# The last four tiles before the experts side by side, and all expert rows padded early

### Which function is being tuned?

```python
h = cat(tokens(x), txt); h = h + local_attention(layernorm(h))     # windows of 4, stride 2
u = layernorm(h)
y = u + attention(rms_norm(u, n1w))                                # 16 heads, 4 groups, causal
z = rms_norm(y, n2w)
topv, topi = top_k(z @ router_w + router_b, 2); w = softmax(topv)
moe = sum_k w[k] * (silu(z @ W1[topi[k]] + b1) * (z @ W2[topi[k]] + b2)) @ W3[topi[k]] + b3
out = h + y + moe
```

### What does the change do?

- The tiles 31 to 34, and the way back of tile 30, no longer use the shared banks one after the other: their transposes, projections and router products lie in seven banks (2, 3, 4, 5, 6, 7, 0), and several of them are in flight together.
- The six routing groups have other bounds; the choice of each is cut in four parts that stand ahead of a tile's step in VectorE's order; group 3 is chosen inside the loop, and groups 4 and 5 behind it.
- The whole of `xs_d` (39,680 rows) is filled with zero rows in 45 stores: three in each of twelve steps of the local attention, nine in the first causal groups. The eight stores at addresses read from the totals are gone.
- The expert numbers of the slots are written before the row addresses, and slot 0's weights are loaded upon them (`d_slot`), ahead of the rest of the address arithmetic.
- ScalarE and VectorE take slot 0's rows in after three of the eight pieces of its weights.

```diff
-GROUPS = ((0, 8), (8, 17), (17, 26), (26, 31), (31, 35))
-RING = 26
+GROUPS = ((0, 8), (8, 17), (17, 24), (24, 28), (28, 32), (32, 35))
+RING = 28
+FILLS = XROWS // (128 * ZR)
+def choose_at(n, part):
+    return GROUPS[n][1] + 1 + (part if n < 2 else part // 2)
+def place_at(n):
+    return choose_at(n, 3) + 1
...
 # SyncE
+            def fill(n):
+                lo = n * 128 * ZR
+                k = min(ZR, (XROWS - lo) // 128)
+                sp.dma_start(xs_d[lo:lo + 128 * k, :].rearrange("(p r) n -> p r n", p=128), zero[:, 0:k, :])\
+                  .then_inc(s_zeroed, 16)
...
-                    for n in range(SPARE * R // 128 // ZR):
...
-                if j == 12:
+                if 3 <= j < 15:
+                    for n in range(3):
+                        fill(3 * (j - 3) + n)
+                if j == 15:
...
+                if 2 * n + 36 <= FILLS:
+                    for k in range(2 * n + 36, min(2 * n + 38, FILLS + 1)):
+                        fill(k)
...
-            sp.wait_ge(d_pad, 1)
-            for e in range(E):
-                at = sp.value_load(spare_u[0:1, e:e + 1], min_val=0, max_val=E * CAP - R)
-                sp.dma_start(xs_d[bass.ds(at, R), :].rearrange("(p r) n -> p r n", p=128), zero[:, 0:R // 128, :])\
-                  .then_inc(s_pad, 16)
...
+            sp.wait_ge(d_slot, 1)
+            load_w12(0, 0)
             sp.wait_ge(d_exp, 1)
-            load_w12(0, 0)
...
-            sp.wait_ge(s_pad, 16 * E)
 # TensorE
-            for c in range(NGRP - 1, NT + 1):
-                c_turns(c)
-                c_products(c)
-            taken(NT)
-            places(len(GROUPS) - 1).then_inc(g_pre, 1)
+            z_turn(31, bank[2][:, 0:D])
+            z_turn(32, bank[2][:, D:2 * D]).then_inc(z_tr, 1)
+            z_turn(33, bank[3][:, 0:D])
+            z_back(30, bank[3][:, D:2 * D]).then_inc(z_tr, 1)
+            taken(NT - 5)
+            places(3, psB).then_inc(g_pre, 1)
+            pe.wait_ge(z_ev, 1)
+            z_project(bank[4][:, 0:D], at[0][:, 0:D]).then_inc(z_mm, 1)
+            z_project(bank[5][:, 0:D], at[0][:, D:2 * D]).then_inc(z_mm, 1)
+            pe.wait_ge(z_ev, 2)
+            z_project(bank[0][:, 0:D], at[1][:, 0:D]).then_inc(z_mm, 1)
+            z_route(bank[0][:, 256:256 + E], at[1][:, D:2 * D]).then_inc(z_rt, 1)
+            z_back(31, bank[6][:, 0:D])
+            z_back(32, bank[6][:, D:2 * D]).then_inc(z_tr, 1)
+            z_back(33, bank[7][:, 0:D]).then_inc(z_tr, 1)
...
+            z_turn(34, bank[2][:, 0:D]).then_inc(z_tr, 1)
...
 # GpSimd: when the roots of the next group are taken
-                    if n == len(GROUPS) - 2 and i == hi - 2:
+                    if n == 2 and i == lo + 3 or n in (3, 4) and i == lo:
                         scale(n + 1)
 # ScalarE and VectorE, slot 0
-            for p in range(WP):
+            for p in range(EARLY):
                 w12_high(0, 0, p)
             m_in(0, 0)
+            for p in range(EARLY, WP):
+                w12_high(0, 0, p)
 # VectorE
+            place_in(3, psB)
+            z_sum(31, bank[4][:, 0:D], 1)
...
+            z_sum(32, bank[5][:, 0:D], 2)
+            total(3)
+            weigh(3)
...
+            z_sum(33, bank[0][:, 0:D], 3)
+            for i in range(*GROUPS[3]):
+                c_norm(i)
+            choose(4, 0)
+            choose(4, 1)
+            z_sum(34, bank[4][:, 0:D], 4)
+            choose(4, 2)
+            choose(4, 3)
...
+            for part in range(4):
+                choose(5, part)
...
+            v.tensor_copy(eidx_u[:, :, 0:SIX - 1], eidx[:, 0:FULL].rearrange("p (a b) -> p a b", a=HALF))\
+             .then_inc(d_slot, 1)
```

More of the change, by code:

```diff
@@ L179, in quads_before, with norm_at @@
     return min(NGRP // 2, -(-(TAILS.index(c) + 1) * 128 // (4 * TR)))
+def choose_at(n, part):
+    return GROUPS[n][1] + 1 + (part if n < 2 else part // 2)
+def norm_at(i):
+    lo, hi = [g for g in GROUPS if g[0] <= i < g[1]][0]
+    return hi + 1 + (i - lo if hi < 17 else (i - lo) // 2)
+def place_at(n):
+    return choose_at(n, 3) + 1
 def ring(i):
@@ L385, in program @@
         c_st = [sem(f"c_st{s}") for s in range(2)]
+        z_tr, z_ev, z_mm, z_rt, z_pl = (sem(n) for n in ("z_tr", "z_ev", "z_mm", "z_rt", "z_pl"))
         lg = sb("lg", [128, NT, E])
@@ L422, in program @@
         row_u = sb("row_u", [1, HALF, SIX], U32)
-        spare_u = sb("spare_u", [1, E], U32)
-        d_exp, d_pad, d_ch = sem("d_exp"), sem("d_pad"), sem("d_ch")
-        s_pad = sem("s_pad")
+        d_exp, d_slot, d_ch = sem("d_exp"), sem("d_slot"), sem("d_ch")
         s_out = [sem(f"s_out{n}") for n in range(len(GROUPS))]
@@ L518, in _ @@
                     sp.dma_start(hu_d[LAST * 128:, :], hu[:, LAST].rearrange("p k n -> p (k n)")).then_inc(l_sl, 16)
+                if j == 1:
                     sp.wait_ge(s_fill, 1)
-                    for n in range(SPARE * R // 128 // ZR):
-                        lo = E * CAP + n * ZR * 128
-                        sp.dma_start(xs_d[lo:lo + ZR * 128, :].rearrange("(p r) n -> p r n", p=128),
-                                     zero[:]).then_inc(s_zeroed, 16)
-                if j == 12:
+                if 3 <= j < 15:
+                    for n in range(3):
+                        fill(3 * (j - 3) + n)
+                if j == 15:
                     sp.dma_start(out_f[ROWS:, :].rearrange("(p r) n -> p r n", p=128), zero[:, :, 0:D])\
@@ L574, in _ @@
                     load_b(n + 3, (n + 3) % 2)
+                if n == NGRP:
+                    store_r(NGRP // 2 - 1)
                 load_hu(n)
+                if 2 * n + 36 <= FILLS:
+                    for k in range(2 * n + 36, min(2 * n + 38, FILLS + 1)):
+                        fill(k)
+                if n == NT - 2:
+                    load_tail(TAILS[-1])
                 if n >= 2:
@@ L579, in _ @@
                     load_tail(n)
-                if n % 2 == 0 and 0 < n <= NGRP:
+                if n % 2 == 0 and 0 < n < NGRP:
                     store_r(n // 2 - 1)
-                if n == NGRP:
-                    load_tail(TAILS[-1])
             store_c(NT - 2)
             store_c(NT - 1)
-            sp.wait_ge(d_pad, 1)
-            for e in range(E):
-                at = sp.value_load(spare_u[0:1, e:e + 1], min_val=0, max_val=E * CAP - R)
-                sp.dma_start(xs_d[bass.ds(at, R), :].rearrange("(p r) n -> p r n", p=128), zero[:, 0:R // 128, :])\
-                  .then_inc(s_pad, 16)
             sp.wait_ge(c_res, NT)
@@ L630, in load_m @@
                 load_down(j, s)
+            sp.wait_ge(d_slot, 1)
+            load_w12(0, 0)
             sp.wait_ge(d_exp, 1)
-            load_w12(0, 0)
-            sp.wait_ge(s_zeroed, 16 * (1 + SPARE * R // 128 // ZR))
-            sp.wait_ge(s_pad, 16 * E)
+            sp.wait_ge(s_zeroed, 16 * (2 + FILLS))
             for n, (lo, hi) in enumerate(GROUPS):
@@ L872, in c_turns, with places @@
                 last.then_inc(c_tr, 1)
-            def places(n):
+            def places(n, ps):
                 lo, hi = GROUPS[n]
                 size = hi - lo
-                dst = psB[:, 288:288 + size * E]
+                dst = ps[:, 288:288 + size * E]
                 pe.wait_ge(g_om, n + 1)
@@ L905, in c_products @@
                                          start=(k == 0), stop=(k == KC - 1))
-                for n, (lo, hi) in enumerate(GROUPS[:-1]):
-                    if c == hi + 2:
-                        last = places(n)
+                for n in range(len(GROUPS) - 3):
+                    if c == place_at(n):
+                        last = places(n, psB)
                 last.then_inc(c_mm, 1)
@@ L957, in _, with z_turn @@
                 b_group(g)
-            for c in range(NGRP - 1, NT + 1):
-                c_turns(c)
-                c_products(c)
-            taken(NT)
-            places(len(GROUPS) - 1).then_inc(g_pre, 1)
+            def z_turn(i, dst):
+                g = PAIRS[i]
+                if g is not None:
+                    pe.wait_ge(b_on, 2 * (g + 1))
+                    turned = dst.rearrange("p (h m t) -> p h m t", h=2, m=2)
+                    for m in range(2):
+                        last = pe.transpose(turned[:, :, m, :], og[g % 4][:, m, :], ident[:])
+                    return last
+                pe.wait_ge(c_in, 16 * (TAILS.index(i) + 1))
+                return transposes(dst, ac)
@@ new lines, in z_back, with z_project, z_route @@
+            def z_back(i, dst):
+                pe.wait_ge(c_h2, i + 1)
+                return transposes(dst, img[:, ring(i), 0, 0:D])
+            def z_project(dst, src):
+                for k in range(KC):
+                    last = pe.matmul(dst, src[:, k * 128:(k + 1) * 128], wo_sb[:, k, :], start=(k == 0), stop=(k == KC - 1))
+                return last
+            def z_route(dst, src):
+                for k in range(KC):
```

(195 more changed lines are left out.)

### What did one profiled run look like?

How to read it: one execution, slowest core, us unless ns; L and a number is a source line. 1 busy time by engine, 2 the same in 40 slices (tenths; PEclk the granted TensorE clock), 3 DMA queues, 4 the chain that set the end, 5 groups by cost and what they waited for, 6 DMA issues and landing times.

```text
span 1522.9 us, 30410 instructions
## 1 busy us (share of the span) xinstructions
PE 1372.3 (90%) x10046; PEld 1249.1 (82%) x10046; DVE 1184.7 (78%) x2583; ACT 911.9 (60%) x2472; POOL 495.7 (33%) x614
## 2 busy tenths in 40 slices
PE   7799999855999999998519999999999999999997
PEld 4466666544888798887319999999999999999997
DVE  0399999994777877877348888788888888888885
ACT  2334444423666565655227787787777877777775
POOL 1367887773000310402431222212222222123222
PEclk9899999977999999998559999999999999999999
DMA  3413321223111221322385777786777767877773
GB/s 126 108 33 101 85 73 42 69 60 97 46 53 59 86 77 45 111 60 70 98 268 182 221 212 211 222 258 202 207 235 226 232 203 207 260 224 203 215 227 70
DMA packets 145227, 220.13 MB, mean 145 GB/s; under 512 B 24226, under 2 KB 105776, under 8 KB 145072
## 3 DMA queue, kind: packets, MB, share of 16 engines
q1 hardware_dynamic: 130624, 198.84, 40.9%
q0 software_dynamic: 14448, 19.35, 7.6%
HBM read 175.18 MB, written 42.96 MB: 143 GB/s over the span
## 4 chain that ended last, share of the span: by engine, by line
PE 66%; DVE 19%; ACT 3%; issue 3%; DMA 1%; POOL 1%; SPq 1%; POOLq 0%; DVEq 0%; ACTq 0%
PE bank L989 31%; PE bank L1017 14%; DVE mem L1573 4%; DVE mem L1548 3%; DVE sc L1552 3%; PE bank L804 3%; PE bank L826 3%; PE bank L900 2%; PE bank L814 2%; DVE mem L1578 2%; PE bank L783 2%; PE bank L981 1%; PE bank L767 1%; PE bank L788 1%; PE bank L851 1%
## 5 line engine op out<-in xcount | busy, mean ns | idle before, releaser
L989 PE MATMUL bank<-xmh,w12h 128*128 128x256 f32 (+1 forms) x1344 | 379.2, 282 | 4.3 <-DVE xml L1934 4.3
L989 PE MATMUL bank<-xmh,w12l 128*128 128x256 f32 (+1 forms) x1344 | 379.5, 282 | 0.0
L989 PE MATMUL bank<-xml,w12h 128*128 128x256 f32 (+1 forms) x1344 | 379.5, 282 | 0.0
L1486 POOL DMA_INDIRECT out_rows<-mem,idm x77 | 123.3, 1602 | 437.0 <-ACT mem L1339 398.8
L989 PEld LDWEIGHTS bank<-xmh,w12h 128*128 128x128 f32 x1344 | 259.1, 193 | 4.7 <-DVE xml L1934 4.7
L989 PEld LDWEIGHTS bank<-xmh,w12l 128*128 128x128 f32 x1344 | 259.0, 193 | 0.0
L989 PEld LDWEIGHTS bank<-xml,w12h 128*128 128x128 f32 x1344 | 259.0, 193 | 0.0
L1306 ACT ACTIVATE mem<-bank,mem 128x256 f32<-128x256 f32 (+1 forms) x336 | 153.0, 455 | 162.0 <-issue 107.0
L1958 DVE SCALAR_TENSOR_TENSOR mem<-bank,mem 128x256 f32<-128x256 f32 (+1 forms) x336 | 154.1, 458 | 111.1 <-ACT mem L1306 111.1
L1934 DVE TENSOR_TENSOR w12l<-w,w12h 128x512 fp32r<-128x512 f32 x336 | 218.1, 690 | 15.3 <-ACT w12h L1326 15.2
L1326 ACT CAST w12h<-w 128x512 fp32r<-128x512 f32 x336 | 191.8, 624 | 21.2 <-DMA w<-in_w 21.2
(11 more groups left out here) (226 smaller groups left out, 2873.0 us busy)
## 6 DMA issues: line engine op xcount, KB each, us to landing
w<-in_w SPq DMA_DIRECT2D x84, 1024.0 KB, 7.0
w3s<-in_w SPq DMA_DIRECT2D x42, 1024.0 KB, 6.2
mem<-xs_d SPq DMA_DIRECT2D x35, 258.0 KB, 2.9
hu_d<-mem SPq DMA_DIRECT2D x35, 256.0 KB, 3.2
mem<-hu_d SPq DMA_DIRECT2D x64, 128.0 KB
mem<-in_xp SPq DMA_DIRECT2D x19, 384.0 KB
mem<-in_b SPq DMA_DIRECT2D x42, 128.0 KB, 6.4
us_d<-mem SPq DMA_DIRECT2D x35, 128.0 KB, 2.8
```

Source lines behind the costliest of these rows:

```text
L989: last = pe.matmul(ps, w[c], x[c], start=(q == 0), stop=(q == len(parts) - 1))
L1486: nc.gpsimd.indirect_dma_start(out=out_f[:, :], out_offset=bass.IndirectOffsetOnAxis(ap=idm[s][m][:], axis=0), in_=ym[s][:, m], in_offset= ...
```

### What were the times without the change?

| what | value |
|---|---|
| device time, median of 3 (lowest to highest) | 1526.31 us (1525.03 to 1526.54) |
| profiled execution, device time | 1524.77 us |
| its span in the profile | 1522.9 us |
| busy: TensorE / VectorE / ScalarE / GpSimd | 1372.3 / 1184.7 / 911.9 / 495.7 us |
| moved by DMA over the span | 220.13 MB, 145 GB/s |
| TensorE busy and granted clock, 640 to 680 us | 39.73 of 40 us, 1.00 |
| the same, 767 to 794 us | 1.16 of 27 us, 0.50 |

### What did the forecast say?

The prediction took the seam between attention and experts as the place, with GpSimd's scatters ending last after the change. First expert product at 780 instead of 794.16, 14 us less, 1 us taken off: 1513 us, between 1505 and 1522.

### Faster or slower?

Run time went down by 2.2%.

The changed kernel takes 1492.86 us (1491.03 to 1493.8) beside 1526.36 us for the kernel before: a ratio of 0.9781, with a 95% interval of 0.9764 to 0.9798.

The account below looks back on a forecast made before the run.

Parts of the forecast that it names:

- the seam: Between attention tiles and experts: TensorE at half clock from 724 to 767, then idle; first expert product at 780, not 794.16.
- the sum: Whole kernel: 14 us less from an earlier first expert product, expert work unchanged from there, 1 us taken off: 1513.
- loss elsewhere: Outside the seam: 1 us of the 14 us gain taken off, with no place named.
- GpSimd's scatters: At the seam: they end last after the change, 1.26 us each, the last ending near 772.
- the remaining 22: Scatters of groups 3 to 5, 11 tiles: 27.7 us, with about 3 us for two reciprocal roots 31 us without a gap.
- The first of them: Group 3's first scatter, chosen inside the loop: estimated at 741, where GpSimd before idled 12.30 us until 750.61.
- the landing and loading behind the last: After the last scatter near 772: about 3 us of landing and 3 us of loading, rows at 778.
- the eight padding stores: SyncE's stores from 767.50, ahead of slot 0's weights at 778.97: the change takes them off the chain before the expert rows.
- The feared way to a slower time: Local attention: 45 fills, some 41 MB; 2 us waits in each of twelve steps add 24 us, 1537 us; slower 0.07.

### Why was the prediction wrong?

The way was right, the size was not: 1513 us were forecast, 1492.86 measured.

The step that failed is that nothing but the seam would change: the sum counted 14 us there, took off one for loss elsewhere, and gave the attention loop no gain. The main cause of the missing 20 us is VectorE's order inside that loop. The change cuts the choice of experts for the first two groups into four small parts, spreads their norms, and puts choice and norms of every group in the loop ahead of each tile's residual sum. From tile 0's output projection on TensorE to tile 30's the loop went from 319.24 to 302.18 us. With the old order alone put back in the changed kernel it took 321.46 us, and the kernel 1513.84 us, ratio 0.9909 to the kernel before: little but the seam's gain is left then, which is what was forecast. The gain needs the new order; whether it needs the new bounds of the groups as well stays open, since the last two steps of the loop, which went from 20.70 to 12.76 us, took 13.17 with the old order too, and the old order lost its time in the steps ahead of them instead. The prediction looked for TensorE's lack of work only in the windows from 724 us on; earlier windows of the same trace have it busy for 35.96 of 40 us at 480 to 520 and 36.09 at 600 to 640, stretches in which a group was routed, and the prediction left them out as well as the lines of the diff that act there.

How the order works: VectorE used to wait for the tile's router product (24.0 us in the loop), and then did the routing in one piece in front of the maximum that the next exponential needs. In the step behind tile 10 the sum, the routing and two norms put 3.44 us ahead of it; ScalarE waited 1.88 us, TensorE 1.70. Ahead of the sum, choice and norms fill the wait, which fell to 10.1 us. Putting only the place back cost 8.57 us of the loop, only the size of the parts 3.15, both together 19.28. What the two cost together beyond the sum of their costs, 7.56 us, is for the most part TensorE's clock: with both undone its idle time in the loop grew by 9.04 us, about as much as in the two alone, and its busy time by 10.24 instead of 0.79 and 2.05, for the same matmuls, at a mean granted clock of 0.97 instead of 1.00.

The seam as a whole came out close, in part because its terms erred both ways. From tile 30's projection to the first expert product the prediction had 724.3 to 780, some 55.7 us; it took 54.34, where 69.84 had stood. GpSimd's scatters are what ends last there, as it said: the remaining 22 ran for 30.19 us (31 forecast, with two roots among them; one lay there, the other ahead of the first scatter). The first of them came 13.64 us after the projection of tile 30 (16.7 forecast), and the landing and loading behind the last took 8.02 us (6 forecast).

One term was right in the sum and wrong in its reason. The prediction put the eight padding stores on the chain at the seam. In the trace before they do stand in the chain, from 767.50 to the weights' start at 778.97; but once the scatters end last they cost little. With the stores back and the fills gone the seam took 57.49 us, 3.15 us more, and the kernel 1495.7 us, which the time doesn't part from 1492.86. The stores hold back slot 0's weights, which then go out 0.19 us behind the last scatter and not 6.4 us ahead of it, and that scatter takes 7.22 us to land instead of 4.74. How much of the seam's gain each other part of the change brings (the tiles side by side, the smaller last groups) no run shows; the trace shows where it lies: 12.65 us less from tile 30 to the next group's first scatter, 4.15 less behind the last scatter, 2.93 less from the rows to the first product (only three of eight weight pieces now go ahead of the rows), and 4.23 more for the extra scatters.

The feared way to a slower time did not come about. Of the 45 fills, 37 MB more traffic in all, 36 went through the local attention, at a DMA share of 0.48 instead of 0.39 from 120 to 160 us with VectorE busy for 38.92 of 40 us either way. They cost at most 0.4 us from its first output projection to tile 0 (302.51 beside 302.15, and 302.33 without the fills). The 2.01 us by which tile 0 came later are for the most part older: 1.65 of them were there at that first output projection, at 104.58 us, just ahead of the first fill at 104.66. With the fills gone tile 0 came no sooner, at 407.81 us. No run shows why the start of the execution differs by so much.

### What carries over to other kernels?

Where two engines feed each other in a loop, put an engine's side work in front of the instruction that waits for its partner, in pieces that fit into that wait, and keep it away from the instructions that the partner's next step needs. Read the windows of the whole loop for stretches in which the bounding engine falls short, also where its mean share is over 90%, and ask which lines of a diff act there. Taking a store off the chain of waits gains little where something else lands about as late; first see which of the things waited for lands last, and what the store holds back behind it.

### What was not expected of the hardware?

Short waits changed TensorE's speed. In the kernel before, the granted clock was 1.00 in the loop up to 516 us, then 0.86 and 0.71 in the windows from 516 to 524 us, around waits of 1.70 and 0.61 us, none longer. With VectorE's old order put back in the changed kernel, the four matmuls of a tile's output projection took 1.91 us behind a wait of 1.71 and 1.13 a step later; the granted clock was 0.50 from 632 to 636 us, around the first, and 1.00 from 644 to 648, around the second (1.2 and 2.4 GHz). In that kernel 9.04 us more idle time came with 10.24 us more busy time for the same matmuls. With only the place put back, 6.52 us more idle time, in waits of at most 1.30 us, came with 2.05. The Trainium skill says in TensorE: Matmul & The Clock Gate, What's actually happening, that the array's clock is gated by how busy it has lately been; these rows agree with it.

The landing of a scatter of 128 rows depends on what was sent off just ahead of it. In the changed kernel it took 2.7 us from its issue with no weights in flight, 7.2 us when 2 MB of weights went out 0.06 us ahead, and 4.74 us when they had gone out 6.4 us ahead.
